# First attention of a two-layer decoder: first chunk's scores made tile by tile, GpSimd's bias adds placed beside VectorE's sums

## The edit

VectorE makes the first chunk's scores as the four tiles arrive: when tile s is there, the products of its query with the keys of tiles 0 to s, then of the earlier queries with its key. These are seven products and seven sums of one to four tiles' width, in place of four and four of full width; the number of elements is the same. Later chunks keep their form. The products raise a semaphore of their own, and GpSimd waits for it: the bias add of tile i of a chunk waits for one of the chunk's last four products. The zeros that GpSimd sends to DRAM go out behind the first chunk's adds.

```diff
--- before.py
+++ after.py
@@ -580,6 +580,7 @@
         s_sh = sem("a0_shift")
         s_ex = sem("a0_exp")
         s_dve = sem("a0_dve")
+        s_prod = sem("a0_prod")
         s_cx = sem("a0_cx")
         s_used = sem("a0_used")
         s_bkb = sem("c0_bkb")
@@ -588,6 +589,8 @@
         bkb = sb("bkb", [P, KD, P], F32)
         W_PS, C_PS = PS[:, 6 * BANK:7 * BANK], PS[:, 7 * BANK:8 * BANK]
         LOADS_C = 16 * (len(env.loads["c"]) + 1)
+
+        products = lambda c: 2 * B - 1 + B * c
         ZR = 8
 
         with nc.Block() as block:
@@ -787,16 +790,20 @@
                 pool.memset(zt[:, :], 0.0).then_inc(s_zt, 1)
                 pool.memset(env.mhalf, -0.5)
                 val.init(pool)
-                pool.wait_ge(s_zt, 1)
+                pool.wait_ge(s_wa, 16 * (len(env.loads["a"]) - 2))
                 pool.wait_ge(s_x, 16)
-                for i in range(0, ETILES, ZR):
-                    n = min(ZR, ETILES - i)
-                    pool.dma_start(env.xg[i * P:(i + n) * P, :].rearrange("(a p) n -> p a n", p=P),
-                                   zt[:, :].unsqueeze(1).to_broadcast([P, n, D])).then_inc(s_zd, 16)
-                pool.wait_ge(s_wa, 16 * (len(env.loads["a"]) - 2))
 
                 for c in range(TB):
-                    tail.pool_residual(pool, c, lambda t: w["a0_bout"])
+                    for i, t in enumerate(tiles(c)):
+                        pool.wait_ge(s_prod, products(c) - B + i + 1)
+                        last = pool.tensor_tensor(env.x[:, t, :], env.x[:, t, :], w["a0_bout"], ALU.add)
+                    last.then_inc(tail.s_xb, 1)
+                    if c == 0:
+                        pool.wait_ge(s_zt, 1)
+                        for i in range(0, ETILES, ZR):
+                            n = min(ZR, ETILES - i)
+                            pool.dma_start(env.xg[i * P:(i + n) * P, :].rearrange("(a p) n -> p a n", p=P),
+                                           zt[:, :].unsqueeze(1).to_broadcast([P, n, D])).then_inc(s_zd, 16)
                     if c >= 1:
                         tail.pool_rstd(pool, c - 1)
                 tail.pool_rstd(pool, TB - 1)
@@ -811,16 +818,40 @@
                     ins.then_inc(s_dve, 1)
                     dve.wait_ge(s_dve, steps[0])
 
-                def attend(c):
-                    v5 = qkv[:, c % 2, :, :].rearrange("p s (h n) -> p s h n", n=3 * HD)
+                def first_scores(v5):
+
+                    made = 0
+                    for s in range(B):
+                        dve.wait_ge(s_qkv, s + 1)
+                        for keys_of in range(2 if s else 1):
+                            n = s if keys_of else s + 1
+                            pr = prod[:, made % 2, 0:n, :].rearrange("p t (h d) -> p t h d", d=HD)
+                            if keys_of:
+                                q, k = v5[:, 0:n, :, 0:HD], v5[:, s, :, HD:2 * HD].unsqueeze(1).to_broadcast([P, n, H, HD])
+                                to = sc[:, 0:n, s, :]
+                            else:
+                                q, k = v5[:, s, :, 0:HD].unsqueeze(1).to_broadcast([P, n, H, HD]), v5[:, 0:n, :, HD:2 * HD]
+                                to = sc[:, s, 0:n, :]
+                            made += 1
+                            dve.tensor_tensor(pr, q, k, ALU.mult).then_inc(s_prod, 1)
+                            dve.wait_ge(s_prod, made)
+                            last = dve.tensor_reduce(to, pr, AX, ALU.add)
+                    return last
+
+                def scores(c, v5):
                     dve.wait_ge(s_qkv, B * (c + 1))
                     for s in range(B):
                         pr = prod[:, s % 2, :, :].rearrange("p t (h d) -> p t h d", d=HD)
-                        link(dve.tensor_tensor(pr, v5[:, s, :, 0:HD].unsqueeze(1).to_broadcast([P, B, H, HD]),
-                                               v5[:, :, :, HD:2 * HD], ALU.mult))
+                        dve.tensor_tensor(pr, v5[:, s, :, 0:HD].unsqueeze(1).to_broadcast([P, B, H, HD]),
+                                          v5[:, :, :, HD:2 * HD], ALU.mult).then_inc(s_prod, 1)
+                        dve.wait_ge(s_prod, products(c) - B + s + 1)
                         last = dve.tensor_reduce(sc[:, s, :, :].rearrange("p t h -> p (t h)"),
                                                  prod[:, s % 2, :, :].rearrange("p t (h d) -> p (t h) d", d=HD), AX, ALU.add)
-                    link(last)
+                    return last
+
+                def attend(c):
+                    v5 = qkv[:, c % 2, :, :].rearrange("p s (h n) -> p s h n", n=3 * HD)
+                    link(scores(c, v5) if c else first_scores(v5))
                     link(dve.tensor_reduce(mx[:, :, :], sc[:, :, :, :].rearrange("p s t h -> p s h t"), AX, ALU.max))
                     dve.tensor_tensor(sc[:, :, :, :], sc[:, :, :, :],
                                       mx[:, :, :].unsqueeze(2).to_broadcast([P, B, B, H]),
```

## The program it belongs to

```python
def _L0_attn_ref(query, in_proj_weight, in_proj_bias, out_proj_weight, out_proj_bias):
    S, B, E = query.shape                       # 4, 512, 256
    lin = jnp.einsum('sbe,fe->sbf', query, in_proj_weight) + in_proj_bias
    lin = lin.reshape(S, B * H, 3, hd)
    q, k, v = lin[:, :, 0, :], lin[:, :, 1, :], lin[:, :, 2, :]
    scores = jnp.einsum('sbd,tbd->bst', q, k) * scale
    attn = jax.nn.softmax(scores.astype(jnp.float32), axis=-1).astype(scores.dtype)
    ctx = jnp.einsum('bst,tbd->sbd', attn, v).reshape(S, B, E)
    out = jnp.einsum('sbe,fe->sbf', ctx, out_proj_weight) + out_proj_bias
    return out

x = _layernorm(x + _L0_attn_ref(x, ...), axis=-1)
x = _layernorm(x + _L0_xattn_ref(x, ctx_512, ctx_512, ...), axis=-1)
...
```

## Where the time went without the edit

| what | value |
|---|---|
| time, median of 3 (lowest, highest) | 1486.35 us (1486.03, 1488.92) |
| the profiled execution: time, span | 1485.92 us, 1483.9 us |
| the first block in the span | 0 to about 160 us |
| 40 to 60 us: busy PE, DVE, ACT | 18.20, 18.97, 8.15 us of 20 |
| 80 to 100 us: busy PE, DVE, ACT | 19.10, 15.65, 8.74 us of 20 |
| granted TensorE clock at 60 to 80, 80 to 100, 140 to 160 us | 0.91, 1.00, 0.81 |
| L739 of the first chunk's tiles, starts | 16.14, 19.35, 22.55, 25.75 us |
| first score product L819, start | 26.60 us |
| L819 and L821 as a rule, each | 1.22 us |
| L219, the four of a chunk, by chunk | 3.02, 3.03, 1.38, 1.38 us |
| L132, four tiles, third and fourth time | 2.91, 2.94 us |
| ScalarE's exponential of the last chunk (L764), start, idle before it | 124.83 us, 3.54 us, released by VectorE |

### One profiled run, no edit

The page is one execution under the profiler, slowest core; times in us unless marked ns, Lnnn a source line. Parts: engine busy times, 40 slices in busy tenths (PEclk is TensorE's granted clock), DMA queues, the critical chain, the costliest instruction groups (busy, mean ns, idle before and its releaser), DMA issues. The chain is left out here.

```text
span 1483.9 us, 24888 instructions
## 1 busy us (share of the span) xinstructions
PE 1366.9 (92%) x9358; PEld 761.9 (51%) x9358; DVE 1060.3 (71%) x2351; ACT 774.2 (52%) x1067; POOL 317.3 (21%) x407
## 2 busy tenths in 40 slices
PE   6897899989999989869998889999999999999996
PEld 3565578856899877423435422333333333333285
DVE  4987466661122127968984799999999999997077
ACT  2344366621111112336663316888888888888754
POOL 3110322243000017743435350000000000000011
PEclk9999899999999999969999869999999999999999
DMA  9548533356988842765422550343222343220001
GB/s 339 197 139 251 162 124 127 124 171 225 300 277 298 276 150 82 217 219 147 126 65 73 166 162 2 86 101 81 68 67 68 85 102 80 68 67 2 1 1 57
DMA packets 152842, 198.68 MB, mean 134 GB/s; under 512 B 15724, under 2 KB 124800, under 8 KB 152595
## 3 DMA queue, kind: packets, MB, share of 16 engines
q1 hardware_dynamic: 141004, 165.34, 36.7%
q0 software_dynamic: 9200, 29.64, 6.5%
q10 hardware_dynamic: 2518, 2.13, 0.5%
HBM read 136.08 MB, written 60.70 MB: 133 GB/s over the span
## 5 line engine op out<-in xcount | busy, mean ns | idle before, releaser
L2194 DVE TENSOR_REDUCE xa_part<-psum 128x1 f32<-128x512 f32 (+1 forms) x768 | 462.6, 661 | 21.4 <-PE psum L2045 19.6
L2145 ACT ACTIVATE xa_P<-psum 128x1024 f32<-128x1024 f32 (+1 forms) x416 | 403.4, 1020 | 103.5 <-PE psum L2069 102.9
L2069 PE MATMUL psum<-sa_Q,xa_K 48*128 48x512 bf16 (+3 forms) x1664 | 267.2, 381 | 3.9 <-DMA sa_Q<-xa_mrow 2.9
L2045 PE MATMUL psum<-xa_K,sa_Q 48*128 48x512 bf16 (+1 forms) x768 | 239.6, 389 | 4.5 <-DVE xa_part L2194 1.5
L2085 PE MATMUL psum<-xa_P,xa_V 128*32 128x512 f32 (+1 forms) x1664 | 222.7, 607 | 0.4 <-ACT xa_P L2145 0.4
L2045 PEld LDWEIGHTS psum<-xa_K,sa_Q 48*128 48x128 bf16 x768 | 59.3, 94 | 233.0 <-DVE xa_part L2194 161.0
L2069 PEld LDWEIGHTS psum<-sa_Q,xa_K 48*128 48x128 bf16 (+3 forms) x1664 | 105.8, 97 | 68.6 <-ACT xa_P L2145 20.8
L2191 DVE CUSTOM_DVE_ANT_0 psum<-psum,cf_sb 128x512 f32<-128x512 f32 (+1 forms) x240 | 111.3, 519 | 17.7 <-PE psum L2045 17.1
L1334 PEld LDWEIGHTS psum<-xtT,wgu 128*128 128x128 f32 x992 | 115.5, 192 | 5.8 <-issue 4.6
L1334 PE MATMUL psum<-xtT,wgu 128*128 128x128 f32 x992 | 115.9, 275 | 1.4 <-issue 0.8
L2145 ACT ACTIVATE sa_P<-psum 128x1024 f32<-128x1024 f32 (+3 forms) x128 | 83.4, 702 | 48.4 <-PE psum L2069 48.4
(11 more groups left out here) (250 smaller groups left out, 2134.7 us busy)
## 6 DMA issues: line engine op xcount, KB each, us to landing
wgu<-in_f_gu SPq DMA_DIRECT2D x31, 1024.0 KB
xa_K<-kx SPq DMA_DIRECT2D x192, 100.1 KB, 4.9
wdn<-in_f_dn SPq DMA_DIRECT2D x31, 512.0 KB
vx<-xv_v SPq DMA_DIRECT2D x48, 256.0 KB, 3.4
xa_V<-vx POOLq DMA_DIRECT2D x16, 768.0 KB, 6.5
sa_Q<-qs SPq DMA_DIRECT2D x64, 96.0 KB, 2.3
sa_K<-ks SPq DMA_DIRECT2D x64, 96.0 KB, 2.4
sa_Q<-qx SPq DMA_DIRECT2D x64, 96.0 KB, 2.3
```

Of the source, the lines that this page charges most:

```text
L2045: last = pe.matmul(out[:, 0:width], hb.q(u)[tile:tile + HALF, to, qt * P:(qt + 1) * P], hb.k(u)[tile:tile + HALF, to, cut[e]:cut[e] + widt ...
L2069: last = pe.matmul(out(j), hb.k(u)[tile:tile + depth, to, kt * P:kt * P + r], hb.q(u)[tile:tile + depth, to, q0(kt):L], start=(half == 0), ...
L2145: act.activation(Pr[0:r, (u * KT + kt) % PR, h:h + 2, 0:w_], S_PS(p)[0:r, :, 0:w_], ACT.Exp, scale=SCALE).then_inc(s_exp, 1)
L2194: dve.tensor_reduce(part[:, g % 2, col + qt, e:e + 1], src[:, 0:cut[e + 1] - cut[e]], AX, ALU.max).then_inc(s_1free, 1)
```

## Timing with the edit

The edit hardly moved the run time (-0.37%).

The changed kernel took 1481.09 us (median of 14 runs, 1477.10 to 1486.27), the kernel before 1486.66 us (median of 14 runs, 1483.38 to 1490.11). The ratio is 0.9963, with a 95% interval of 0.9952 to 0.9973: faster by 0.37%, or 5.5 us (4.0 to 7.1).

What follows compares the result with a forecast made beforehand. VectorE was taken to pace the block, twice meeting TensorE's output step. Early scores 0 us, norms 3.3, clock up to 1.4 more (4.7 in all); 3.9 was taken, giving 1482.4 us, 1480.3 to 1485.6 eight times in ten.

Steps and rivals of the forecast that it cites:

- The main cause: Norms of the first two chunks: L219 without GpSimd's adds takes 1.38 us instead of 3.02, 1.64 us each, 3.3 in all.
- The early scores: First chunk: scores some 9 us earlier, but VectorE then waits at the residual add for the output copy: 0 us gained.
- The adds beside the sums: A 0.73 us add fits beside a 1.22 us sum; if not, products of three chunks wait up to 2.9 us each.
- The first norm's share: First chunk's 1.64 us: TensorE, waiting 3.86 us for L219, moves forward, and so does the second chunk's output VectorE awaits.
- the extra from the clock: TensorE's L139 behind the first norm: with a 2.2 us pause the clock may hold, up to 1.4 us more.

## Looking back

### Why the prediction was right

1482.4 us was predicted, in a range of 1480.3 to 1485.6, and 1481.09 us was measured.

**The main cause.** GpSimd's bias adds (L132 before, L799 now) no longer run beside the four VectorE instructions that apply the norm (L219) in the first two chunks. Those took 3.02 and 3.03 us with the adds beside them and take 1.38 us without. That was forecast as twice 1.64 = 3.3 us, and the way from the first copy of q, k and v to the last chunk's exponential became 3.17 us shorter (108.69 to 105.52; 3.24 in a second trace). With only the adds moved and the scores made as before, the kernel took 1480.68 us, ratio 0.9961: the whole gain. With only the first of the two norms freed the ratio was 0.9986, with only the second 0.9988. Compared at the same granted clock, by a straight line through the times of 125 executions, the change is worth 3.4 us (about 0.8 either way), which is the size of the two norms. Of the other 2 us of the measured 5.5, about 1.4 go with a higher clock in the changed kernel's executions (0.9595 on average, 0.958 before); why it was higher is open.

**The early scores.** They were to gain nothing, since VectorE would get to the first residual add early and wait there for the output copy, which follows a TensorE said to be busy without a break. It does pause, for 0.90 us just before the output matmuls, but as long in both kernels. VectorE waits 4.65 us there now (L186), and with the early scores alone, the adds left where they were, the kernel took 1486.98 us, ratio 1.0005. Even the product that had been stretched to 5.54 us cost next to nothing: before the change the add started at 63.71 us, 0.07 us behind the end of the copy, and with the product at 1.22 us and the scores as before, VectorE waits 4.22 us there.

**The adds beside the sums.** An add of 0.73 us was to fit beside a sum of 1.22 us; if it didn't, the products behind it would be held up and the kernel slower, about 1489 us. It runs from 48.50 to 49.22 us and ends 0.37 us before the next product, so that didn't happen. But the place isn't what matters: with all sixteen adds run at the start without a gate, over scores and softmax, the ratio was 0.9965. The adds have to be away from the norm, no more.

**The first norm's share goes through TensorE.** That both gains would carry was argued from the waits: TensorE waited 3.86 us for the first chunk's L219 and VectorE 3.03 us for the second chunk's output copy. Both waits are still there (2.18 and 3.21 us), and that copy came 2.63 us earlier, of which 1.12 us were there before the changed code began; the other 1.51 us are the 1.68 by which TensorE could start sooner, less 0.17 for which its matmuls ran slower. With only the first norm free, 1.29 us of it reached the last exponential.

**The step that missed: the extra from the clock.** The shorter pause of TensorE before it turns the first chunk's x, 2.2 us for 3.8, was to perhaps keep TensorE's clock up in the matmuls behind it (L139, 1.97 us where 1.04 is the rule) and give up to 1.4 us; 0.6 us of that was put into the forecast. The pause is 2.18 us, and L139 still takes 1.97 us in both traces of the change. The clock held in only one of five traces with the short pause, that of the kernel with all adds at the start, where L139 and the projection behind it took 3.61 us, against 4.99 to 5.30 in the other four. Its size was right where it did hold: 4.92 - 3.61 = 1.3 us. The two traces of the change have their extra elsewhere: the last chunk's output matmuls L166 took 3.69 us instead of 5.38. 3.2 + 1.7 = 4.9 us, inside the measured 4.0 to 7.1. That this holds for the other runs isn't shown: with only the adds moved the same matmuls took 6.68 us in the one trace, and the kernel is as fast in its runs. So it is partly luck that the forecast of 3.9 us, with a wrongly placed 0.6 in it, is near: the norms gave what was said, and the clock gave more, at a place that wasn't named. A part of the 5.5 us may also be the scatter of the runs. The Trainium skill, in "TensorE: Matmul & The Clock Gate", Part 1, says of a kernel's start that the slow phase is run-variable: the same kernel measures 6, 11, or 14 cold matmuls. The traces here show the like in mid-kernel: behind a pause of 3.8 us the same eight L139 took 1.97, 1.09 and 1.97 us in the traces of three kernels that are alike in this stretch.

**The contention of the adds.** The Trainium skill, in "GPSIMD Engine Reference", 8. Key points, names contention between GpSimd and VectorE instructions "in a 2-port perf mode or with two SBUF inputs". L219 has one tensor input, so by that rule it would have to be of the first kind. In which mode it runs no trace shows: one takes 0.40 us for 256 elements, close to the 0.42 us of an instruction with two inputs of that size, where a plain copy takes 0.29. The traces show that it suffers and the sums, which have one input too, don't (1.22 us in all cases). For two inputs they agree only in part: a product took 5.54 us beside GpSimd's first eight adds in the kernel before, while another, of 768 elements, took 0.95 us, its plain time, beside the sixteen adds that were all put at the start.

### What to carry to other kernels

Before you move work off an engine's busy stretch, find the next point at which that engine waits for another: what is won ahead of such a wait is lost in it (here 9.6 us of earlier scores), and only what is won on the chain behind it stays (here 3.2 us in two short norms). An add on a side engine is cheap or dear by what stands beside it: keep it away from the instructions on the chain that it stretches (here a norm, from 1.38 to 3.02 us), and let it run beside those that it doesn't, or that have slack behind them. One trace of a kernel is one draw of TensorE's clock; compare the way to a fixed point in the stretch that was changed, and take the total from many runs.

### What the runs showed of the hardware that was not expected

- GpSimd's adds held up the norm every time and products very unequally. The four L219 of a chunk went from 1.38 us to between 3.01 and 3.03 in all six cases. Products with two inputs went from 1.22 to 5.54 us in one case, from 1.22 to 1.63 in another, and not at all in a third (0.95 us for 768 elements). GpSimd pays too: the four adds of the changed kernel's first chunk have a median of 0.73 us and a longest of 1.47, and of the eight adds beside the product of 5.54 us seven took 0.71 to 0.75 us and the last 1.70.
- From the first norm of the second block to the end, code that is the same in all kernels, the eight traces took 1288.9 to 1294.6 us: 5.7 us of scatter, more than the change itself is worth.
- The same sixteen matmuls L166, behind pauses of 2.75 to 2.96 us, took 3.69, 3.69, 5.38 and 6.68 us in four of the traces. The clock granted while they ran was 1.00, 1.00, 0.68 and 0.55 on average. The length of the pause didn't tell them apart: 2.75 us came before 3.69 us in one trace and before 5.38 us in another.
